# Pattern attention over normalised tokens: more chunks turned in blocks, and a third of the subtraction on ScalarE

## The chip, the cores and the metric

The kernel runs on one core of one Trainium2 chip. The metric is the device time of one execution in microseconds (us), the median of several.

## The reference

x has shape (8, 200, 288, 128): 8 batches of 57600 tokens with 128 channels, float32. Each batch is normalised in 32 groups of 4 channels over all its tokens; a softmax over 128 patterns of the query's products with the pattern keys weighs the patterns, and the result is added to x.

```
pat_k  = pattern @ Wk.T + bk
v      = (x - mean_group(x)) / sqrt(var_group(x) + 1e-5)
qry    = v @ Wq.T + bq
weight = softmax(qry @ pat_k.T / sqrt(128))
out    = x + weight @ pattern
```

## The kernel before

The products before the softmax are folded into one matrix: `A_sb` (128 x 128, set up once) and the constant row `bias_c`. For each batch the normalisation is folded in as well, as `M_sb` (line 460) and `bias_sb` (line 464). So each token tile needs: its x turned so that channels lie on partitions, one product with `M_sb` (logits), a maximum and a subtraction, a turn of the logits, an exponential, and one product with the patterns, whose last column gives the softmax's sum.

Tokens go in chunks of nine tiles of 128 tokens (0.59 MB), 50 chunks a batch. A step or group `g` is three tiles, so a batch has 150 steps and the kernel 1200. In the step loop each engine works on another group, in an order that is fixed in the code:

- TensorE (line 644 on): `turn_x(s)` (line 587), `logits(s-1)`, `turn_logits(s-3)` (line 622), `mix(s-4)` (line 629).
- ScalarE: `evacuate_x(s)` (line 363) copies the turned x out of PSUM; `store` issues the output of a finished chunk; `scale(s-5)` multiplies the mix by the reciprocal of the sum; `exponential(s-3)`.
- VectorE: `largest(g)` (line 466), a reduction for each of three tiles that adds the bias in place and gives the maximum; `shift(g)` (line 473), the subtraction of the maximum from all three tiles in one instruction; `reciprocal(g-3)`; and between these the statistics of the next batch (`pair_stats`, 160 instructions a batch), spread over the steps by `stats_due` from the start points `STATS_FROM`.
- GpSimd adds x and the scaled mix in place (line 353).
- SyncE issues the reads: one loop turn per chunk waits for the chunk's store (line 251), refills its place (`x_sb` is a ring of eight chunks, line 248), reads a chunk of a later batch ahead for the statistics (`load_ahead`, `slab`), and issues block reads.

Each chunk is read twice, once for the statistics (`slab`) and once for the result (`x_sb`); the last ten chunks of a batch are held in `slab` and read once. Some chunks are read a third time in blocks: `in_blocks(w)` (line 176) names them. For these, four transfers of 144 KB (line 298) bring x in rows of 32 channels, placed so that a 32 x 32 block transpose on VectorE (`turn_blocks`, line 487, one instruction a step) makes the turned x that the logits need. TensorE's x turn and ScalarE's evacuation fall away for the three steps of such a chunk. Before, these are every fifth chunk from chunk 16 on, and every second of the last batch. The transposes are made some steps ahead of their use (`turn_step`, line 205), the reads issued `READ_LEAD` chunks ahead.

```
return w >= BLOCKS_FROM and (a % 2 == 0 and a > 0 if b == B - 1 else a % 5 == 3)
...
last = dve.tensor_tensor_reduce(own, own, bias_sb[:, :], 1.0, LOWEST, ALU.add, ALU.max,
                                top[:, g % RING, t:t + 1])
```

Of the kernel before, what the change touches and what calls it, by code (L numbers as in the profile page):

```python
# [5 lines left out]
ALU = mybir.AluOpType  # L6
# [4 lines left out]
P = 128  # L11
# [15 lines left out]
RING = 3  # L27
# [6 lines left out]
RAWS, LAST_RAWS = 2, 4  # L34
READ_LEAD = 9
# [4 lines left out]
STATS_FROM_FIRST = (0, 36, 61, 85, 110, 134)  # L40
RING_READ_LEAD = 3
LOWEST = -3.0e38

TURN_LAG = 3
# [5 lines left out]
STATS_FROM = (0, 29, 55, 81, 108, 134)  # L50
AHEAD_FROM = 6
# [5 lines left out]
def program(nc, x, pattern, Wq, bq, Wk, bk, out):  # L57
# [12 lines left out]
    SPARE = TILES * K  # L70

# [3 lines left out]
    with ExitStack() as ctx:  # L75
# [11 lines left out]
        top = sb("top", [P, RING, TILES])  # L87
# [42 lines left out]
        maxed = sem("maxed")  # L130
        shifted = sem("shifted")
        logits_turned = sem("logits_turned")
# [43 lines left out]
        def in_blocks(w):  # L176

            b, a = divmod(w, CHUNKS)
            return w >= BLOCKS_FROM and (a % 2 == 0 and a > 0 if b == B - 1 else a % 5 == 3)
# [12 lines left out]
        def raw_of(n):  # L192

            i = raw_place(n)[0]
            return raw_sb[:, i, :] if i < RAWS else slab[:, 0, i - RAWS, :]
# [9 lines left out]
        def turn_step(w, i):  # L205

            return w * GROUP_CHUNK + (2 * i - 5 if w >= (B - 1) * CHUNKS else 4 * i - 10)
# [27 lines left out]
        def _(sp):  # L235
# [36 lines left out]
            def load_ahead(b, a):  # L272

                at = a - AHEAD_FROM
# [40 lines left out]
        def _(pool):  # L315
# [27 lines left out]
            for g in range(G):  # L343
                b, k = divmod(g, STEPS)
                if b + 1 < B:
# [4 lines left out]
                    if k == POOL_RSTD_AT:  # L350
                        inverse_std(b + 1)
                wait_group(pool, scaled, g)
# [4 lines left out]
        def _(act):  # L357
# [20 lines left out]

            def exponential(g):
# [13 lines left out]
            for s in range(G + STORE_LAG):  # L393
                if s in turn_number and s >= TURNED_AHEAD:
                    evacuate_x(s)
                if s >= STORE_LAG and (s - STORE_LAG) % GROUP_CHUNK == GROUP_CHUNK - 1:
# [7 lines left out]
        def _(dve):  # L404
# [7 lines left out]
            dve.tensor_scalar(A_sb[:, :], turn_ps[:, 0, 0:K], inv_sqrt_d, None, ALU.mult).then_inc(set_dve, 1)  # L412
            dve.tensor_scalar(bias_c[:, :], turn_ps[:, 0, K:2 * K], inv_sqrt_d, None, ALU.mult).then_inc(set_dve, 1)
# [52 lines left out]
            def largest(g):  # L466
                for t in range(TILES):
                    own = tile(logit_ps, g % BANKS, t)
                    last = dve.tensor_tensor_reduce(own, own, bias_sb[:, :], 1.0, LOWEST, ALU.add, ALU.max,  # L469
                                                    top[:, g % RING, t:t + 1])  # L470
                last.then_inc(maxed, 1)

            def shift(g):
                wait_group(dve, logits_turned, g - RING)
                dve.wait_ge(maxed, g + 1)
                dve.tensor_tensor(shift_sb[:, g % RING, :].rearrange("p (t k) -> p t k", t=TILES),  # L476
# [204 lines left out]
```

## Time and profile before

| | |
|---|---|
| median of 3 runs | 2452.63 us (2448.41 to 2455.84) |
| the profiled execution | 2451.48 us, span 2449.3 us |
| TensorE busy (matmuls) | 2348.3 us, 96% |
| VectorE busy | 2286.1 us, 93% |
| ScalarE busy | 1947.5 us, 80% |
| GpSimd busy | 1230.1 us, 50% |
| moved by DMA | 719.10 MB, mean 294 GB/s |
| granted clock, mean | 0.995 of 2.4 GHz |

In the profile PE is TensorE's matmuls, PEld its weight loads, which run beside them; DVE is VectorE, ACT ScalarE, POOL GpSimd, SP SyncE; SPq and ACTq are the queues on which these issue transfers. L598 is line 598 of the kernel. Busy time is the union of an engine's instructions; neighbours overlap, so an engine's pace is read from the distance between starts rather than from durations.

### The profile page before, as it was taken

The numbers are of one execution on the slowest core, as the hardware profiler recorded it, in microseconds if no ns is written. First come the engines' busy times: TensorE is split into PE (matmuls) and PEld (weight loads), VectorE is DVE, ScalarE is ACT, GpSimd is POOL, SyncE is SP. The second block draws the span as 40 slices with busy tenths as digits, with TensorE's granted clock in tenths as the row PEclk, the third lists the DMA queues.
The fourth block names the chain that finished last, engine by engine and source line by source line (L and its number), as shares of the span: only waits on it lengthen the run. The fifth ranks groups of instructions, "written<-read, shape, count | busy, mean of one in ns | idle before, by whom it ended". The sixth has DMA issues, their size and how long they took to land.

```text
span 2449.3 us, 71044 instructions
## 1 busy us (share of the span) xinstructions
PE 2348.3 (96%) x20853; PEld 2326.5 (95%) x20853; DVE 2286.1 (93%) x11231; ACT 1947.5 (80%) x5728; POOL 1230.1 (50%) x1241
## 2 busy tenths in 40 slices
PE   0699999999999999999999999999999999999998
PEld 0599999999999999999999999999999999999998
DVE  6899999999999999999999999999999999988897
ACT  0487878888888888888888888888788878888887
POOL 0154545555555555555455555555455545555555
PEclk9899999999999999999999999999999999999999
DMA  9789999899979999899997999989999899787995
GB/s 391 291 296 302 333 294 293 252 328 329 328 256 296 320 313 323 250 294 328 323 325 239 315 327 325 300 251 311 321 314 292 264 312 322 230 225 200 272 274 183
DMA packets 587528, 719.10 MB, mean 294 GB/s; under 512 B 443408, under 2 KB 443792, under 8 KB 587152
## 3 DMA queue, kind: packets, MB, share of 16 engines
q1 hardware_dynamic: 528832, 478.42, 66.0%
q10 hardware_dynamic: 58320, 236.15, 24.6%
q8 instruction: 177, 2.90, 0.5%
q14 instruction: 199, 1.63, 0.2%
HBM read 478.54 MB, written 235.93 MB: 292 GB/s over the span
## 4 chain that ended last, share of the span: by engine, by line
PE 90%; DMA 3%; SPq 2%; DVE 2%; issue 1%; ACT 0%; POOL 0%; POOLq 0%; DVEq 0%; ACTq 0%
PE mix_ps L633 32%; PE logit_ps L618 31%; PE turn_ps L626 15%; PE xT_ps L598 11%; SPq L298 2%; DVE stats L423 2%; DMA slab<-in_x_dram 2%; DMA raw_sb<-in_x_dram 1%; SPq L238 0%; DMA out_dram<-x_sb 0%; ACT y_sb L375 0%; DVE shift_sb L476 0%; PE logit_ps L577 0%; ACT prob_sb L382 0%; DVE logit_ps L469 0%
## 5 line engine op out<-in xcount | busy, mean ns | idle before, releaser
L353 POOL TENSOR_TENSOR x_sb<-x_sb,y_sb 128x384 f32<-128x384 f32 x960 | 964.8, 1005 | 877.6 <-ACT y_sb L375 877.6
L375 ACT ACTIVATE y_sb<-mix_ps,rsum 128x128 f32<-128x128 f32 x3600 | 1062.0, 366 | 283.8 <-DVE rsum L485 241.6
L469 DVE CUSTOM_DVE_ANT_0 logit_ps<-logit_ps,bias_sb 128x128 f32<-128x128 f32 x3600 | 939.6, 315 | 82.5 <-PE logit_ps L618 63.7
L633 PE MATMUL mix_ps<-pat_aug,prob_sb 128*128 128x129 f32 x7200 | 1008.0, 276 | 7.4 <-ACT prob_sb L382 3.0
L633 PEld LDWEIGHTS mix_ps<-pat_aug,prob_sb 128*128 128x128 f32 x7200 | 899.2, 192 | 18.4 <-issue 12.4
L618 PE MATMUL logit_ps<-M_sb,xT_sb 128*128 128x128 f32 x5382 | 749.7, 275 | 11.0 <-DVE shift_sb L476 11.0
L618 PEld LDWEIGHTS logit_ps<-M_sb,xT_sb 128*128 128x128 f32 x5382 | 672.8, 192 | 12.2 <-DVE shift_sb L476 12.2
L476 DVE TENSOR_TENSOR shift_sb<-logit_ps,top 128x384 f32<-128x384 f32 x1200 | 643.5, 536 | 18.2 <-DVE top L469 0.9
L423 DVE BATCH_NORM_STATS2 stats<-slab 128x6 f32<-128x360 f32 x1280 | 651.5, 519 | 4.2 <-DMA slab<-in_x_dram 4.2
L382 ACT ACTIVATE prob_sb<-turn_ps 128x384 f32<-128x384 f32 x1200 | 600.6, 500 | 18.2 <-PE turn_ps L626 18.2
L626 PE MATMUL turn_ps<-ident,shift_sb 128*128 128x128 f32 x3600 | 590.4, 273 | 0.0
L368 ACT ACTIVATE xT_sb<-xT_ps 128x384 f32<-128x384 f32 x897 | 443.8, 495 | 122.5 <-PE xT_ps L598 100.7
L469 DVE DVE_READ_ACCUMULATOR2_ANT top<- 128x1 f32 x3600 | 502.0, 139 | 0.0
L626 PEld LDWEIGHTS turn_ps<-ident,shift_sb 128*128 128x128 f32 x3600 | 435.2, 142 | 0.0
L598 PE MATMUL xT_ps<-ident,x_sb 128*128 128x128 f32 x2205 | 361.5, 273 | 0.0
L353 POOL TENSOR_TENSOR slab<-slab,y_sb 128x384 f32<-128x384 f32 x240 | 241.2, 1005 | 226.9 <-ACT y_sb L375 226.9
L598 PEld LDWEIGHTS xT_ps<-ident,x_sb 128*128 128x128 f32 x2205 | 266.2, 142 | 0.0
L485 DVE RECIPROCAL rsum<-mix_ps 128x3 f32<-128x3 f32 x1200 | 201.5, 168 | 3.3 <-PE mix_ps L633 2.3
L618 PE MATMUL logit_ps<-M_sb,raw_sb 128*128 128x128 f32 x1242 | 173.0, 275 | 0.0
L618 PEld LDWEIGHTS logit_ps<-M_sb,raw_sb 128*128 128x128 f32 x1242 | 155.2, 192 | 0.0
L598 PE MATMUL xT_ps<-ident,slab 128*128 128x128 f32 x576 | 97.4, 282 | 54.2 <-DMA slab<-in_x_dram 53.7
L494 DVE STREAM_TRANSPOSE raw_sb<-raw_sb 128x384 f32<-128x384 f32 x201 | 115.1, 573 | 25.5 <-DMA raw_sb<-in_x_dram 25.3
(53 smaller groups left out, 360.6 us busy)
## 6 DMA issues: line engine op xcount, KB each, us to landing
slab<-in_x_dram SPq DMA_DIRECT2D x400, 576.0 KB, 7.5
x_sb<-in_x_dram SPq DMA_DIRECT2D x320, 576.0 KB, 6.0
out_dram<-x_sb ACTq DMA_DIRECT2D x320, 576.0 KB, 5.8
out_dram<-slab ACTq DMA_DIRECT2D x80, 576.0 KB, 4.4
raw_sb<-in_x_dram SPq DMA_DIRECT2D x268, 144.0 KB, 6.3
slab<-in_x_dram SPq DMA_DIRECT2D x96, 144.0 KB, 6.0
Wk_sb<-in_L_conv_Wk_dram ACTq DMA_DIRECT2D x1, 64.0 KB, 4.3
pat_aug<-in_L_conv_pattern_dram ACTq DMA_DIRECT2D x1, 64.0 KB, 5.4
```

The source lines that it names most:

```text
L353: pool.tensor_tensor(group_columns(g), group_columns(g), y_sb[:, g % RING, :], ALU.add).then_inc(added, 1)
L368: act.activation(x_columns(g), xT_ps[:, e % BANKS, 0:TILES * P], ACT.Copy).then_inc(x_cols, 1)
L375: last = act.activation(tile(y_sb, g % RING, t), tile(mix_ps, g % BANKS, t, C, W1), ACT.Copy, scale=rsum[:, g % RING, t:t + 1])
L382: act.activation(prob_sb[:, g % RING, :], turn_ps[:, g % BANKS, 0:TILES * P], ACT.Exp).then_inc(probs, 1)
L423: done = dve.bn_stats(stats[:, group, p, :], view[:, :, :, group, :])
L469: last = dve.tensor_tensor_reduce(own, own, bias_sb[:, :], 1.0, LOWEST, ALU.add, ALU.max, top[:, g % RING, t:t + 1])
L476: dve.tensor_tensor(shift_sb[:, g % RING, :].rearrange("p (t k) -> p t k", t=TILES), logit_ps[:, g % BANKS, 0:TILES * K].rearrange("p (t k ...
L485: dve.reciprocal(rsum[:, g % RING, :], sums).then_inc(recips, 1)
L598: last = pe.transpose(tile(xT_ps, e % BANKS, t), x_now[:, t * C:(t + 1) * C], ident[:, :])
L618: last = pe.matmul(tile(logit_ps, g % BANKS, t), x_columns(g)[:, t * P:(t + 1) * P], M_sb[:, b % 2, :], start=True, stop=True)
L626: last = pe.transpose(tile(turn_ps, g % BANKS, t), tile(shift_sb, g % RING, t), ident[:, :])
L633: last = pe.matmul(tile(mix_ps, g % BANKS, t, W1, W1), tile(prob_sb, g % RING, t), pat_aug[:, :], start=True, stop=True)
```

## The change

More chunks are block chunks: chunks 2, 6, 10, ... of each batch (every fourth) from chunk 16 on, and three of every five in the last batch, whose transposes are spread evenly over its steps and whose block buffers grow from four to six. Block reads are issued ten chunks ahead instead of nine, and the start points of the statistics move earlier by up to three steps. In the first batch the reads ahead start one chunk later.

`A_sb` and `bias_c` are negated, so the reduction looks for the minimum of the negated logits and writes them to `shift_sb` in SBUF. The third tile's minimum goes to the new `low_sb` in SBUF, the other two to spare columns of the logits' PSUM bank. VectorE subtracts for two tiles (256 columns), and ScalarE for the third, as an activation with scale -1 and the minimum as its bias, two steps after the group's step number. TensorE's `turn_logits` waits for both. GpSimd gets a wait for the straight read of a block chunk, which TensorE's turn did before.

```diff
--- before.py
+++ after.py
@@ -31,24 +31,28 @@
 
 BLOCK = 32
 BLOCKS = P // BLOCK
-RAWS, LAST_RAWS = 2, 4
-READ_LEAD = 9
+RAWS, LAST_RAWS = 2, 6
+READ_LEAD = 10
+
+LAST_TURNED = (0, 2, 4)
+LAST_GROUPS = len(LAST_TURNED) * GROUP_CHUNK
 BLOCKS_FROM = 16
 
 
 TURNED_AHEAD = HELD * GROUP_CHUNK
-STATS_FROM_FIRST = (0, 36, 61, 85, 110, 134)
+STATS_FROM_FIRST = (0, 33, 58, 83, 109, 134)
 RING_READ_LEAD = 3
-LOWEST = -3.0e38
-
+HIGHEST = 3.0e38
+
+SHIFT_LAG = 2
 TURN_LAG = 3
 MIX_LAG = 4
 RECIP_LAG = 3
 STORE_LAG = 7
 STORES = HELD + XBUFS
 
-STATS_FROM = (0, 29, 55, 81, 108, 134)
-AHEAD_FROM = 6
+STATS_FROM = (0, 27, 53, 80, 108, 134)
+AHEAD_FROM, AHEAD_FROM_FIRST = 6, 7
 SUM_AT, MEAN_AT, SQUARES_AT, MOMENTS_AT, SCALE_AT = 137, 139, 142, 144, 147
 POOL_VARIANCES_AT, POOL_SQUARES_AT, POOL_RSTD_AT = 133, 136, 141
 NORM_PE, NORM_DVE, NORM_POOL = 3, 9, 4
@@ -68,6 +72,7 @@
     means = PAIRS * 2
     G = B * STEPS
     SPARE = TILES * K
+    TOPS = SPARE + 64
 
     x_chunks = x.rearrange("b h w c -> (b h w c)").rearrange("(n p f) -> n p f", p=P, f=CHUNK_T * C)
     out_chunks = out.rearrange("b h w c -> (b h w c)").rearrange("(n p f) -> n p f", p=P, f=CHUNK_T * C)
@@ -84,7 +89,7 @@
         raw_sb = sb("raw_sb", [P, RAWS, CHUNK_T * C])
         xT_sb = sb("xT_sb", [P, RING, TILES * P])
         shift_sb = sb("shift_sb", [P, RING, TILES * K])
-        top = sb("top", [P, RING, TILES])
+        low_sb = sb("low_sb", [P, RING])
         prob_sb = sb("prob_sb", [P, RING, TILES * P])
         y_sb = sb("y_sb", [P, RING, TILES * C])
         rsum = sb("rsum", [P, RING, TILES])
@@ -128,7 +133,9 @@
         x_cols = sem("x_cols")
         logits_ready = sem("logits_ready")
         maxed = sem("maxed")
+        low_ready = sem("low_ready")
         shifted = sem("shifted")
+        last_shifted = sem("last_shifted")
         logits_turned = sem("logits_turned")
         probs = sem("probs")
         mixed = sem("mixed")
@@ -176,7 +183,7 @@
         def in_blocks(w):
 
             b, a = divmod(w, CHUNKS)
-            return w >= BLOCKS_FROM and (a % 2 == 0 and a > 0 if b == B - 1 else a % 5 == 3)
+            return w >= BLOCKS_FROM and (a % 5 in LAST_TURNED and a > 0 if b == B - 1 else a % 4 == 2)
 
 
         by_blocks = [w for w in range(B * CHUNKS) if in_blocks(w)]
@@ -192,7 +199,7 @@
         def raw_of(n):
 
             i = raw_place(n)[0]
-            return raw_sb[:, i, :] if i < RAWS else slab[:, 0, i - RAWS, :]
+            return raw_sb[:, i, :] if i < RAWS else slab[:, (i - RAWS) // SLAB_CHUNKS, (i - RAWS) % SLAB_CHUNKS, :]
 
         def raw_reader(n):
 
@@ -204,7 +211,10 @@
 
         def turn_step(w, i):
 
-            return w * GROUP_CHUNK + (2 * i - 5 if w >= (B - 1) * CHUNKS else 4 * i - 10)
+            if w < (B - 1) * CHUNKS:
+                return w * GROUP_CHUNK + 4 * i - 10
+            e = (block_number[w] - first_last) * GROUP_CHUNK + i
+            return (B - 1) * STEPS + 1 + e * 5 * GROUP_CHUNK // LAST_GROUPS
 
 
         turns = {turn_step(w, i): (w, i) for w in by_blocks for i in range(GROUP_CHUNK)}
@@ -271,7 +281,7 @@
 
             def load_ahead(b, a):
 
-                at = a - AHEAD_FROM
+                at = a - (AHEAD_FROM if b else AHEAD_FROM_FIRST)
                 if at < 0 or at >= HELD_FROM * SLAB_CHUNKS:
                     return
                 j, i = SLAB_BUFS + at // SLAB_CHUNKS, at % SLAB_CHUNKS
@@ -349,6 +359,11 @@
                         squares(b + 1)
                     if k == POOL_RSTD_AT:
                         inverse_std(b + 1)
+                w = g // GROUP_CHUNK
+                if w in block_number and w % CHUNKS >= HELD and g % GROUP_CHUNK == 0:
+
+                    r = b * AGAIN + w % CHUNKS - HELD
+                    pool.wait_ge(x_loaded[r % XBUFS], (r // XBUFS + 1) * 16)
                 wait_group(pool, scaled, g)
                 pool.tensor_tensor(group_columns(g), group_columns(g), y_sb[:, g % RING, :],
                                    ALU.add).then_inc(added, 1)
@@ -376,6 +391,12 @@
                                           ACT.Copy, scale=rsum[:, g % RING, t:t + 1])
                 last.then_inc(scaled, 1)
 
+            def shift_last(g):
+                act.wait_ge(low_ready, g + 1)
+                own = tile(shift_sb, g % RING, TILES - 1)
+                act.activation(own, own, ACT.Identity, bias=low_sb[:, g % RING:g % RING + 1],
+                               scale=-1.0).then_inc(last_shifted, 1)
+
             def exponential(g):
                 wait_group(act, mixed, g - RING)
                 act.wait_ge(logits_turned, g + 1)
@@ -393,6 +414,8 @@
             for s in range(G + STORE_LAG):
                 if s in turn_number and s >= TURNED_AHEAD:
                     evacuate_x(s)
+                if 0 <= s - SHIFT_LAG < G:
+                    shift_last(s - SHIFT_LAG)
                 if s >= STORE_LAG and (s - STORE_LAG) % GROUP_CHUNK == GROUP_CHUNK - 1:
                     store((s - STORE_LAG) // GROUP_CHUNK)
                 if 0 <= s - MIX_LAG - 1 < G:
@@ -409,8 +432,8 @@
             dve.wait_ge(set_pe, 2)
             dve.tensor_scalar(patkT_sb[:, :], logit_ps[:, 0, 0:K], bk_sb[:, 0:1], None, ALU.add).then_inc(set_dve, 1)
             dve.wait_ge(set_pe, 3)
-            dve.tensor_scalar(A_sb[:, :], turn_ps[:, 0, 0:K], inv_sqrt_d, None, ALU.mult).then_inc(set_dve, 1)
-            dve.tensor_scalar(bias_c[:, :], turn_ps[:, 0, K:2 * K], inv_sqrt_d, None, ALU.mult).then_inc(set_dve, 1)
+            dve.tensor_scalar(A_sb[:, :], turn_ps[:, 0, 0:K], -inv_sqrt_d, None, ALU.mult).then_inc(set_dve, 1)
+            dve.tensor_scalar(bias_c[:, :], turn_ps[:, 0, K:2 * K], -inv_sqrt_d, None, ALU.mult).then_inc(set_dve, 1)
 
             def pair_stats(b, p, group):
 
@@ -463,19 +486,24 @@
                 dve.wait_ge(norm_pe, b * NORM_PE + 3)
                 link(b, 9, dve.tensor_tensor(bias_sb[:, :], logit_ps[:, 0, SPARE:SPARE + K], bias_c[:, :], ALU.add))
 
-            def largest(g):
-                for t in range(TILES):
-                    own = tile(logit_ps, g % BANKS, t)
-                    last = dve.tensor_tensor_reduce(own, own, bias_sb[:, :], 1.0, LOWEST, ALU.add, ALU.max,
-                                                    top[:, g % RING, t:t + 1])
+            def low(g):
+                return logit_ps[:, g % BANKS, TOPS:TOPS + TILES - 1]
+
+            def smallest(g):
+
+                wait_group(dve, logits_turned, g - RING)
+                for t in (TILES - 1, *range(TILES - 1)):
+                    at = low_sb[:, g % RING:g % RING + 1] if t == TILES - 1 else low(g)[:, t:t + 1]
+                    last = dve.tensor_tensor_reduce(tile(shift_sb, g % RING, t), tile(logit_ps, g % BANKS, t),
+                                                    bias_sb[:, :], 1.0, HIGHEST, ALU.add, ALU.min, at)
+                    if t == TILES - 1:
+                        last.then_inc(low_ready, 1)
                 last.then_inc(maxed, 1)
 
             def shift(g):
-                wait_group(dve, logits_turned, g - RING)
                 dve.wait_ge(maxed, g + 1)
-                dve.tensor_tensor(shift_sb[:, g % RING, :].rearrange("p (t k) -> p t k", t=TILES),
-                                  logit_ps[:, g % BANKS, 0:TILES * K].rearrange("p (t k) -> p t k", t=TILES),
-                                  top[:, g % RING, :].unsqueeze(2).broadcast_to((P, TILES, K)),
+                own = shift_sb[:, g % RING, 0:(TILES - 1) * K].rearrange("p (t k) -> p t k", t=TILES - 1)
+                dve.tensor_tensor(own, low(g).unsqueeze(2).broadcast_to((P, TILES - 1, K)), own,
                                   ALU.subtract).then_inc(shifted, 1)
 
             def reciprocal(g):
@@ -528,7 +556,7 @@
                     bias(b)
                 if k == MOMENTS_AT and b + 1 < B:
                     moments(b + 1)
-                largest(g)
+                smallest(g)
                 if g in turns:
                     turn_blocks(*turns[g])
                 early = 0 if g in turns else 1
@@ -622,6 +650,7 @@
             def turn_logits(g):
                 wait_group(pe, probs, g - BANKS)
                 pe.wait_ge(shifted, g + 1)
+                pe.wait_ge(last_shifted, g + 1)
                 for t in range(TILES):
                     last = pe.transpose(tile(turn_ps, g % BANKS, t), tile(shift_sb, g % RING, t), ident[:, :])
                 last.then_inc(logits_turned, 1)
```

The order on VectorE, at a step with a block transpose in the middle of the second batch or later (`ISA` is the reduction and its accumulator read; the names are those of the tiles above). Before:

```order
L469 ISA logit_ps,top<-logit_ps,bias_sb 128x128
L469 ISA top 128x1
L494 STREAM_TRANSPOSE raw_sb<-raw_sb 128x384
L476 TENSOR_TENSOR shift_sb<-logit_ps,top 128x384
L485 RECIPROCAL rsum<-mix_ps 128x3
L423 BN_STATS stats<-slab 128x6
```

And with the change:

```order
L497 ISA shift_sb,logit_ps<-logit_ps,bias_sb 128x128
L497 ISA logit_ps 128x1
L522 STREAM_TRANSPOSE raw_sb<-raw_sb 128x384
L506 TENSOR_TENSOR shift_sb<-logit_ps,shift_sb 128x256
L513 RECIPROCAL rsum<-mix_ps 128x3
L446 BN_STATS stats<-slab 128x6
L497 ISA shift_sb,low_sb<-logit_ps,bias_sb 128x128
L497 ISA low_sb 128x1
```

The transpose keeps its place between reductions and subtraction. The reductions write other tiles, and the subtraction covers 256 columns instead of 384, with the minimum from the logits' bank.

The order on ScalarE, where a step with an x turn is followed by the first step of a block chunk, in the first batch. Before:

```order
L368 ACTIVATE xT_sb<-xT_ps 128x384
L375 ACTIVATE y_sb<-mix_ps,rsum 128x128 x3
L382 ACTIVATE prob_sb<-turn_ps 128x384
L388 DMA out_dram<-x_sb 128x1152
L375 ACTIVATE y_sb<-mix_ps,rsum 128x128 x3
L382 ACTIVATE prob_sb<-turn_ps 128x384
```

And with the change:

```order
L383 ACTIVATE xT_sb<-xT_ps 128x384
L397 ACTIVATE shift_sb<-shift_sb,low_sb 128x128
L390 ACTIVATE y_sb<-mix_ps,rsum 128x128 x3
L403 ACTIVATE prob_sb<-turn_ps 128x384
L397 ACTIVATE shift_sb<-shift_sb,low_sb 128x128
L409 DMA out_dram<-x_sb 128x1152
L390 ACTIVATE y_sb<-mix_ps,rsum 128x128 x3
L403 ACTIVATE prob_sb<-turn_ps 128x384
```

One instruction on `shift_sb` has come into each step, ahead of the store's issue, the scale and the exponential, and behind the evacuation where there is one.

## Rows read from the trace of the kernel before

**Rows 1.** The page's head.

```profile
span 2449.3 us, 71044 instructions
```

**Rows 2.** Stretches by time: length, each engine's busy us (instructions), clock, DMA share, GB/s.

```profile
140.00:432.00 292.00, 284.50 (x2516) 282.66 (x2516) 270.76 (x1346) 235.13 (x692) 148.24 (x149) 0.99 0.91 300
432.00:2170.00 1738.00, 1727.95 (x15459) 1717.30 (x15457) 1661.53 (x8259) 1447.46 (x4253) 906.90 (x911) 1.00 0.93 299
2170.00:2440.00 270.00, 269.85 (x2432) 269.64 (x2430) 240.88 (x1249) 219.72 (x663) 148.24 (x148) 1.00 0.84 233
```

**Rows 3.** The page's chain that ended last, by line.

```profile
PE mix_ps L633 32%; PE logit_ps L618 31%; PE turn_ps L626 15%; PE xT_ps L598 11%; SPq L298 2%; DVE stats L423 2%; DMA slab<-in_x_dram 2%; DMA raw_sb<-in_x_dram 1%; SPq L238 0%; DMA out_dram<-x_sb 0%; ACT y_sb L375 0%; DVE shift_sb L476 0%; PE logit_ps L577 0%; ACT prob_sb L382 0%; DVE logit_ps L469 0%
```

**Rows 4.** TensorE in order of time: start, length, line, operation, tiles.

```profile
819.78 0.83 PE L618 MATMUL logit_ps<-M_sb,xT_sb 128*128 128x128 f32 x6
...
821.45 0.49 PE L598 MATMUL xT_ps<-ident,x_sb 128*128 128x128 f32 x3
821.77 0.83 PE L618 MATMUL logit_ps<-M_sb,xT_sb 128*128 128x128 f32 x6
...
823.44 0.83 PE L618 MATMUL logit_ps<-M_sb,xT_sb 128*128 128x128 f32 x6
```

**Rows 5.** Waits: who waited for whom, us in total, times, longest.

```profile
ACT y_sb L375 <- DVE rsum L485: 241.6, 444, 5.0
...
DVE raw_sb L494 <- DMA raw_sb<-in_x_dram: 25.3, 17, 4.8
...
PEld mix_ps L633 <- issue: 12.4, 36, 0.4
...
DVE stats L423 <- DMA slab<-in_x_dram: 4.2, 5, 2.4
```

**Rows 6.** Groups by line: count, busy us, mean ns, idle before and releaser.

```profile
L375 ACT ACTIVATE y_sb<-mix_ps,rsum 128x128 f32<-128x128 f32 x3600 | 1062.0, 366 | 283.8 <-DVE rsum L485 241.6 <-POOL x_sb L353 6.8 <-POOL slab L353 4.5
L618 PEld LDWEIGHTS logit_ps<-M_sb,xT_sb 128*128 128x128 f32 x5382 | 672.8, 192 | 12.2 <-DVE shift_sb L476 12.2
L476 DVE TENSOR_TENSOR shift_sb<-logit_ps,top 128x384 f32<-128x384 f32 x1200 | 643.5, 536 | 18.2 <-DVE top L469 0.9
L469 DVE DVE_READ_ACCUMULATOR2_ANT top<- 128x1 f32 x3600 | 502.0, 139 | 0.0
L598 PE MATMUL xT_ps<-ident,x_sb 128*128 128x128 f32 x2205 | 361.5, 273 | 0.0
L598 PE MATMUL xT_ps<-ident,slab 128*128 128x128 f32 x576 | 97.4, 282 | 54.2 <-DMA slab<-in_x_dram 53.7
L494 DVE STREAM_TRANSPOSE raw_sb<-raw_sb 128x384 f32<-128x384 f32 x201 | 115.1, 573 | 25.5 <-DMA raw_sb<-in_x_dram 25.3
L464 DVE TENSOR_TENSOR bias_sb<-logit_ps,bias_c 128x128 f32<-128x128 f32 x8 | 2.3, 291 | 3.5 <-PE logit_ps L618 2.5 <-PE logit_ps L584 1.0
```

**Rows 7.** ScalarE in order of time, three places.

```profile
823.06 0.34 ACTq L388 DMA_DIRECT2D out_dram<-x_sb  x1
...
830.90 0.50 ACT L382 ACTIVATE prob_sb<-turn_ps 128x384 f32<-128x384 f32 x1
831.27 0.51 ACT L368 ACTIVATE xT_sb<-xT_ps 128x384 f32<-128x384 f32 x1
...
2258.41 0.49 ACT L368 ACTIVATE xT_sb<-xT_ps 128x384 f32<-128x384 f32 x1 [0.20 <-PE xT_ps L598]
2258.80 0.88 ACT L375 ACTIVATE y_sb<-mix_ps,rsum 128x128 f32<-128x128 f32 x3
```

**Rows 8.** A stretch, the page's DMA queues, and SyncE's longest wait.

```profile
780.00:1000.00 220.00, 218.82 (x1957) 217.28 (x1957) 209.04 (x1041) 182.76 (x538) 115.44 (x116) 1.00 0.97 318
...
q1 hardware_dynamic: 528832, 478.42, 66.0%
q10 hardware_dynamic: 58320, 236.15, 24.6%
...
SPq L248 <- DMA out_dram<-x_sb: 865.8, 185, 11.6
```

## The prediction

> **What bounds the kernel now.** I read the page's head first, then the stretches by time, the chain, TensorE's own order of time, the waits, and last the DMA queues.
>
> The span is 2449.3 us [rows 1]; the profiled execution took 2451.48 us, 1.1 us under the median, and my sum starts from that 2451.5. Up to about 120 us the kernel loads and takes statistics; the change leaves that alone. From 140 us on TensorE is busy for 284.50 of 292, then 1727.95 of 1738, then 269.85 of 270 us, at a granted clock of 0.99 to 1.00 (2.4 GHz) [rows 2]. So TensorE sets the time, and the chain says so too: nearly everything in it is its four matmul groups, the x turn with 11% [rows 3]. VectorE is close behind: 1661.53 of 1738 us, 96% [rows 2]. ScalarE has 1447.46 of 1738, 83%.
>
> The pace: a step with an x turn on TensorE goes from 819.78 to 821.77, 1.99 us; the next one, whose x comes in blocks, from 821.77 to 823.44, 1.67 us. The turn itself lasts from 821.45 to 821.77, 0.32 us [rows 4].
>
> There are holes as well. TensorE's matmul row lacks 17.5 us in the first two stretches of [rows 2], its weight-load row 9.3 + 20.7 = 30 us; matmul ends are modelled, so the loads show better what is lost. The waits name two kinds [rows 5]. In front of the mix 12.4 us in 36 pieces of some 0.34 us: mix stands behind the exponential, that behind ScalarE's scale, and the scale waits 241.6 us in all for VectorE's reciprocal. Where three steps of 1.67 us follow each other, VectorE, which needs about 0.96 of the mean step of 1.95 us (1200 steps in some 2340), 1.87, falls behind by 0.2 us a step. The other kind: 25.3 us in which VectorE waits for block reads that land late, and TensorE's logits then for VectorE.
>
> **The change, part by part.**
>
> *Fewer x turns on TensorE.* Block chunks go from 91 (67 before the last batch, 24 in it) to 109 (80 and 29), so 54 steps lose the x turn. The rows of it are x2205 and x576, 927 steps of three [rows 6]; 873 are left. A turn takes 0.32 us by [rows 4], and 0.29 by the chain (11% of 2449.3 over 927). I take 0.32, since it is a distance between starts: 54 x 0.32 = **-17.3 us** (lower end -15.7).
>
> *VectorE.* It gains 54 block transposes of 573 ns, 31 us. Its subtraction covers 256 columns instead of 384. A tensor operation with a PSUM operand took 536 ns for 384 columns and 291 for 128 [rows 6], so 0.957 ns a column and about 414 ns for 256: 0.122 us less in each of 1200 steps, 147 us. What the trace doesn't show is a reduction whose output goes to SBUF and whose minimum goes to PSUM (two tiles of three). The nearest row is the accumulator read of 139 ns; I bound the change by -0.05 and +0.06 us each, the latter 0.12 us a step, which would eat the gain whole. I take 0, because the instructions keep their shapes. VectorE's step then falls from 1.87 to about 1.78 us (-0.122, +0.026 for transposes in a quarter rather than a fifth of the chunks). In a run of three short steps it falls behind by 0.11 a step instead of 0.2, so most holes before the mix close: about -10 of 12.4 us, at worst 0.
>
> *ScalarE.* It gains 1200 activations of 128 columns that subtract for the third tile, and loses 54 evacuations of 0.49. The nearest row is the scale, 366 ns for 128 columns [rows 6]; three of them in a row take 0.88 [rows 7], so 0.26 from start to start and 0.77 until the next instruction can start. From exponential to evacuation it is 0.37, from evacuation to scale 0.39 [rows 7]. A full step thus takes 0.77 + 0.37 + 0.39 = 1.53 before and 1.79 after, or at most 1.90 (0.26 or a whole 0.366), against 1.99; a short one 0.77 + 0.39 + 0.26 = 1.42, at most 1.53, against 1.67. The store's issue, 0.34 us each third step [rows 7], adds at most 0.11 a step. So it fits, with 0.1 us to spare at 0.26, and the cost on the path is nothing; with the whole 0.366 and no issue hidden the cover is just gone, which is a rival below. The new wait stands at the head of its step: it needs the first reduction of a group that TensorE finished a step earlier, and behind it queue the scale and the exponential. TensorE turns the same group one step later, so its second wait finds the result there.
>
> *Reads.* 18 more chunks are read a second time in blocks, 72 more issues on SyncE's queue; it waits 865.8 us for stores at one line alone [rows 8], and an issue of 1.1 to 1.3 us hides in that. The DMA engines are another matter. The stores cost 24.6% of the span for 400 chunks, 1.51 us each; if the 720 straight reads cost the same, 91 block reads have the rest of the 66.0%, 5.85 us each [rows 8]. That is the upper end. The lower comes from comparing stretches: 0.97 of 220 us where each chunk has two reads and a store [rows 8] (about 112 straight transfers and 7 in blocks), 0.84 of 270 us in the last batch [rows 2] (some 84 and 22); both are met by about 1.65 us straight and 4 us in blocks. Two more block chunks a batch therefore ask for 8 to 12 us, where 3% of some 240 us are left. I take 4 and let the ring of eight chunks carry the rest: reads are issued eight chunks before their use. Against that stands the earlier issue of block reads, ten chunks instead of nine, one chunk (5.9 us) more for waits that lasted 25.3/17 = 1.5 us. I book **-8 us** for the logits' holes (12.2 us of weight loads waited for VectorE's subtraction [rows 6]) and **+4 us** for statistics that start one to three steps earlier and find their slab late (4.2 us now [rows 5]; bounds 0 and +15).
>
> *Negation, semaphores, the GpSimd wait, the last batch's schedule.* Two constants change sign in set-up. GpSimd's wait is for a chunk whose straight read was issued eight chunks ago; GpSimd is idle for almost half the span behind ScalarE. In the last batch VectorE has no statistics (240.88 of 270 us [rows 2]), so three chunks in five fit.
>
> Sum: 2451.5 - 17.3 - 10 - 8 + 4 = **2420 us**. Its own range is 2406 (every weight-load hole closes: 2451.5 - 17.3 - 30 = 2404, about) to 2430 (only half of the stalls go, reads cost 10).
>
> **The rivals.**
>
> *VectorE is not relieved.* If the reductions cost 0.04 us more each, 0.12 a step, the stalls stay: 2451.5 - 17.3 = 2434 us. For it: no row shows such a reduction. Against: shapes and operand count stay.
>
> *ScalarE becomes the bound.* If the third tile's subtraction doesn't overlap its neighbours and the store's issue isn't hidden, a full step takes 1.90 + 0.11 = 2.01 against 1.99: 873 x 0.02 = 17 us, which gives back the 17.3, and no hole closes, since mix stands behind the exponential: 2451 us, no difference. Against it: three scales overlap in every step.
>
> *The DMA engines become the bound*, the side on which it is slower. At 5.85 us a block chunk, the stretch of a batch in which three transfers per chunk run asks for 12 us more with 7 us free: each of six and a half batches gets 5 us longer instead of 2 shorter, +32 us; in the last, 5 x 5.85 = 29 us more find 0.16 x 270 = 43 us free [rows 2], and it keeps its gain of 15 x 0.32 = 5 us. That is 2451.5 + 32 - 5, about 2480. It decides from the point at which block reads cost more than 7/2.05 = 3.5 us and the lag of a batch (5 us) exceeds what the ring and the load-light stretch between batches take up. For it: share 0.97. Against: SyncE still spends most of its time waiting for stores, so loads aren't queued up for lack of engines; and the same straight read comes out at 1.51 or 1.65 us, so the busy share is no fixed amount of work. The Trainium skill (DMA: Bandwidth & Descriptors, "Why small descriptors are slow (HBM only)") speaks against the change here: small pieces from HBM carry a fixed overhead per packet, so the bytes understate them. By bytes alone the 18 chunks would cost 27 us of all 16 engines, and this rival would go; by the rows they cost 72 to 105, so on the rule the trace agrees, with 4 to 5.85 us for bytes that take 1.51 straight.
>
> **How the numbers follow.** A measurement can tell about 0.3%, 7.4 us, from no change. My forecast has 0.62, VectorE not relieved 0.17, ScalarE 0.09, DMA 0.12. The first two are faster, 0.79; ScalarE's case is the same, 0.09, with 0.01 of the DMA's case, 0.10; slower 0.11. Range: 2406 to 2446, which takes in the first two with their spread and the half of ScalarE's case in which half of the store's issue stays hidden (2443); the rest of it and the DMA case are left out, 0.17.
>
> **What would show it.** Right: 873 steps of x turns, TensorE at 97%; holes before the mix under 5 us; VectorE down to about 93 to 94% in the middle batches, its subtraction at about 0.41 us; ScalarE at 93 to 98% busy without being waited for; block-read waits under 10 us. Wrong: TensorE's weight loads waiting for the exponential more than 20 us (ScalarE), statistics waiting for slabs more than 30 us, or DMA at 1.0 over whole batches (DMA); the reduction rows over 350 ns (VectorE).

## The result and the profile after

The changed kernel takes 2397.43 us (median of 4 runs, 2397.09 to 2398.24) against 2452.8 us: a ratio of 0.9776, 95% interval 0.9759 to 0.9793. That is 55.4 us less, where 32 were forecast, and it lies below the range (2406 to 2446). The direction and the bound were right, the size was not.

The page's head, the first of its engine totals and its queues, after:

```profile
span 2395.2 us, 71987 instructions
...
PE 2310.2 (96%) x20691; PEld 2300.8 (96%) x20691; DVE 2145.0 (90%) x11285; ACT 2187.2 (91%) x6874; POOL 1227.4 (51%) x1241
...
q1 hardware_dynamic: 612928, 489.04, 69.3%
q10 hardware_dynamic: 58320, 236.15, 25.4%
```

The stretches by time (columns as in [rows 2]):

```profile
140.00:432.00 292.00, 292.00 (x2632) 291.87 (x2632) 266.27 (x1420) 278.59 (x875) 154.87 (x156) 1.00 0.98 314
432.00:2120.00 1688.00, 1688.00 (x15202) 1687.09 (x15201) 1540.09 (x8208) 1607.76 (x5052) 896.41 (x901) 1.00 0.97 310
2120.00:2390.00 270.00, 268.86 (x2416) 268.18 (x2414) 226.59 (x1273) 251.50 (x812) 150.96 (x152) 1.00 0.90 245
```

From 140 us on TensorE's matmul row has no gap: 292.00 of 292, then 1688.00 of 1688 us, where 17.5 us were missing before; its weight loads miss 0.13 + 0.91 us, where 30 were missing. VectorE went from 96% to 91% of the middle stretch (1540.09 of 1688), ScalarE from 83% to 95%. TensorE is the bound still, now without holes.

The groups by line that answer to [rows 6] (CUSTOM_DVE_ANT_0 is VectorE's reduction, DVE_READ_ACCUMULATOR2_ANT its accumulator read):

```profile
L390 ACT ACTIVATE y_sb<-mix_ps,rsum 128x128 f32<-128x128 f32 x3600 | 1054.5, 369 | 62.0 <-DVE rsum L513 53.0 <-POOL x_sb L368 1.1 <-POOL slab L368 0.4
...
L497 DVE CUSTOM_DVE_ANT_0 shift_sb<-logit_ps,bias_sb 128x128 f32<-128x128 f32 x3600 | 895.3, 298 | 197.8 <-PE logit_ps L646 192.3 <-DVE dev L468 1.7
...
L662 PEld LDWEIGHTS mix_ps<-pat_aug,prob_sb 128*128 128x128 f32 x7200 | 898.2, 192 | 2.2 <-ACT y_sb L390 0.6 <-issue 0.4
...
L397 ACT ACTIVATE shift_sb<-shift_sb,low_sb 128x128 f32<-128x128 f32 x1200 | 484.1, 403 | 13.8 <-DVE low_sb L497 13.8
L506 DVE TENSOR_TENSOR shift_sb<-logit_ps,shift_sb 128x256 f32<-128x256 f32 x1200 | 483.0, 403 | 5.5
...
L497 DVE DVE_READ_ACCUMULATOR2_ANT logit_ps<- 128x1 f32 x2400 | 338.5, 141 | 0.0
L626 PE MATMUL xT_ps<-ident,x_sb 128*128 128x128 f32 x2052 | 335.8, 273 | 0.0
...
L522 DVE STREAM_TRANSPOSE raw_sb<-raw_sb 128x384 f32<-128x384 f32 x240 | 143.8, 599 | 0.0
L497 DVE DVE_READ_ACCUMULATOR2_ANT low_sb<- 128x1 f32 x1200 | 98.7, 82 | 0.0
L626 PE MATMUL xT_ps<-ident,slab 128*128 128x128 f32 x567 | 94.5, 280 | 55.3 <-DMA slab<-in_x_dram 53.7 <-ACT x_sb L383 0.7
```

Two groups of the kernel before, which [rows 6] does not have:

```profile
L469 DVE CUSTOM_DVE_ANT_0 logit_ps<-logit_ps,bias_sb 128x128 f32<-128x128 f32 x3600 | 939.6, 315 | 82.5 <-PE logit_ps L618 63.7
...
L633 PEld LDWEIGHTS mix_ps<-pat_aug,prob_sb 128*128 128x128 f32 x7200 | 899.2, 192 | 18.4 <-issue 12.4 <-ACT y_sb L375 4.2
```

2052 + 567 transposes are 873 steps of three, 54 fewer. The subtraction takes 403 ns for 256 columns (414 worked out), and the reductions 298 ns on the mean (315 in the kernel before). The block transpose takes 599 ns instead of 573. ScalarE's subtraction takes 403 ns, more than the 366 ns taken for it. Weight loads for the mix are idle for 2.2 us, 18.4 before.

The waits that answer to [rows 5]:

```profile
DVE shift_sb L497 <- PE logit_ps L646: 192.3, 500, 1.9
...
ACT y_sb L390 <- DVE rsum L513: 53.0, 187, 0.9
...
DVE stats L446 <- DMA slab<-in_x_dram: 4.5, 6, 2.7
...
PEld logit_ps L646 <- DVE shift_sb L506: 1.1, 2, 0.7
```

VectorE's wait for block reads is gone (no idle time before its transposes), ScalarE waits 53.0 us instead of 241.6 for the reciprocal, and VectorE now waits 192.3 us for TensorE: it has become the one that waits. The statistics' wait for their slabs is 4.5 us, as good as before (4.2).

### The profile page after: what moved, and what is told of

It is laid out like the page before. It is cut to its first block, busy times and chain, and to the rows that moved or that the text cites. A ratio compares the mean times of both kernels' runs of the same rounds, so it can differ in the third digit from the quotient of the medians.

```text
span 2395.2 us, 71987 instructions
## 1 busy us (share of the span) xinstructions
PE 2310.2 (96%) x20691; PEld 2300.8 (96%) x20691; DVE 2145.0 (90%) x11285; ACT 2187.2 (91%) x6874; POOL 1227.4 (51%) x1241
## 3 DMA queue, kind: packets, MB, share of 16 engines
q1 hardware_dynamic: 612928, 489.04, 69.3%
q10 hardware_dynamic: 58320, 236.15, 25.4%
## 4 chain that ended last, share of the span: by engine, by line
PE 95%; DVE 2%; DMA 2%; SPq 0%; issue 0%; POOL 0%; ACT 0%; POOLq 0%; DVEq 0%; ACTq 0%
PE mix_ps L662 34%; PE logit_ps L646 34%; PE turn_ps L655 16%; PE xT_ps L626 12%; DVE stats L446 2%; DMA slab<-in_x_dram 2%; SPq L248 0%; PE logit_ps L605 0%; PE logit_ps L612 0%; DVE shift_sb L497 0%; ACT y_sb L390 0%; PE logit_ps L599 0%; POOLq L80 0%; POOL x_sb L368 0%; POOL spread L344 0%
## 5 line engine op out<-in xcount | busy, mean ns | idle before, releaser
L497 DVE CUSTOM_DVE_ANT_0 shift_sb<-logit_ps,bias_sb 128x128 f32<-128x128 f32 x3600 | 895.3, 298 | 197.8 <-PE logit_ps L646 192.3
L646 PE MATMUL logit_ps<-M_sb,xT_sb 128*128 128x128 f32 x5058 | 703.0, 275 | 0.0
L646 PEld LDWEIGHTS logit_ps<-M_sb,xT_sb 128*128 128x128 f32 x5058 | 631.3, 192 | 0.0
L397 ACT ACTIVATE shift_sb<-shift_sb,low_sb 128x128 f32<-128x128 f32 x1200 | 484.1, 403 | 13.8 <-DVE low_sb L497 13.8
L506 DVE TENSOR_TENSOR shift_sb<-logit_ps,shift_sb 128x256 f32<-128x256 f32 x1200 | 483.0, 403 | 5.5
L383 ACT ACTIVATE xT_sb<-xT_ps 128x384 f32<-128x384 f32 x843 | 414.5, 492 | 53.0 <-PE xT_ps L626 10.5
L497 DVE DVE_READ_ACCUMULATOR2_ANT logit_ps<- 128x1 f32 x2400 | 338.5, 141 | 0.0
L626 PE MATMUL xT_ps<-ident,x_sb 128*128 128x128 f32 x2052 | 335.8, 273 | 0.0
L646 PE MATMUL logit_ps<-M_sb,raw_sb 128*128 128x128 f32 x1476 | 205.4, 275 | 0.0
L646 PEld LDWEIGHTS logit_ps<-M_sb,raw_sb 128*128 128x128 f32 x1476 | 184.5, 192 | 0.0
```

Source lines behind the costliest of these rows:

```text
L383: act.activation(x_columns(g), xT_ps[:, e % BANKS, 0:TILES * P], ACT.Copy).then_inc(x_cols, 1)
L397: act.activation(own, own, ACT.Identity, bias=low_sb[:, g % RING:g % RING + 1], scale=-1.0).then_inc(last_shifted, 1)
L497: last = dve.tensor_tensor_reduce(tile(shift_sb, g % RING, t), tile(logit_ps, g % BANKS, t), bias_sb[:, :], 1.0, HIGHEST, ALU.add, ALU.min ...
L506: dve.tensor_tensor(own, low(g).unsqueeze(2).broadcast_to((P, TILES - 1, K)), own, ALU.subtract).then_inc(shifted, 1)
L626: last = pe.transpose(tile(xT_ps, e % BANKS, t), x_now[:, t * C:(t + 1) * C], ident[:, :])
L646: last = pe.matmul(tile(logit_ps, g % BANKS, t), x_columns(g)[:, t * P:(t + 1) * P], M_sb[:, b % 2, :], start=True, stop=True)
```

## The experiments

Theory A was that VectorE's load made the stalls; theory B, that late block reads did. Three kernels of a first series take one part of the change alone or leave one out, a fourth takes out the additional block chunks. All were timed beside the kernel before, whose median was 2451.79 us there. Of each edit the lines that matter are shown, without their indentation.

**The softmax part alone** (reductions, subtraction and ScalarE's third tile as in the change, all else as before):

```diff
-largest(g)
+smallest(g)
+shift_last(s - SHIFT_LAG)
```

> Only the softmax part of the change (negated constants, minimum written to SBUF, ScalarE subtracting the third tile); block chunks, read lead and statistics as before. Theory A (VectorE was the cause of the stalls: relieved of 128 columns a step it no longer falls behind): all of the roughly 36 us of stalls go, about 2416 us, and weight loads wait under 5 us in all. Theory B (late block reads were the cause): they stay, about 2445 to 2452 us. Both share it: about 2433 us, with the holes before the mix gone and those before the logits left (12 us of weight loads waiting for VectorE's subtraction).

2439.43 us, ratio 0.9944 (0.9923 to 0.9965): 12.4 us, 6 us short of what was expected if both theories hold. Its weight loads:

```profile
L643 PEld LDWEIGHTS logit_ps<-M_sb,xT_sb 128*128 128x128 f32 x5382 | 673.2, 192 | 15.3 <-DVE shift_sb L503 15.3
...
L659 PEld LDWEIGHTS mix_ps<-pat_aug,prob_sb 128*128 128x128 f32 x7200 | 900.1, 192 | 5.0 <-ACT y_sb L387 2.5 <-issue 1.3
```

The holes before the mix shrink from 18.4 to 5.0 us, those before the logits stay, at 15.3 us. So A holds for the former and not for the latter.

**The read lead alone:**

```diff
-READ_LEAD = 9
+READ_LEAD = 10
```

> The kernel before with one number changed: block reads issued ten chunks ahead instead of nine. Theory A: nothing changes, 2448 to 2453 us. Theory B: the late reads are gone (VectorE's 25.3 us of waits for them under 5 us) and most of 36 us with them, 2416 to 2425 us. Both: 2433 to 2440 us, with the 36 holes before the mix left.

2431.14 us, ratio 0.9907 (0.9888 to 0.9926): 20.7 us, from one number, and 2 us more than was expected if both hold. Its waits, and the weight loads of the mix:

```profile
PEld mix_ps L633 <- issue: 11.7, 34, 0.4
...
DVE raw_sb L494 <- DMA raw_sb<-in_x_dram: 0.3, 1, 0.3
```

```profile
L633 PEld LDWEIGHTS mix_ps<-pat_aug,prob_sb 128*128 128x128 f32 x7200 | 898.7, 192 | 13.9 <-issue 11.7 <-ACT y_sb L375 1.3
```

The wait for block reads went from 25.3 to 0.3 us; 34 of the 36 small holes before the mix are still there. B holds for those before the logits, and it is the larger part. The four executions of this kernel lie within 1.2 us; those of the kernel before, beside it, scatter over 12 us.

**The change without its softmax part** (109 block chunks, lead of ten, new start points; reductions and subtraction as before):

```diff
-smallest(g)
+largest(g)
-pe.wait_ge(last_shifted, g + 1)
```

> The change without its softmax part: 109 block chunks, lead of ten, new start points of the statistics, but maximum and subtraction on VectorE alone as before. Theory A: 18 us fewer by the x turns, stalls stay or grow since VectorE has 54 transposes more and less time: 2430 to 2445 us. Theory B: equal to the change, 2397 to 2402 us. Both: 2410 to 2425 us.

2416.42 us, ratio 0.9848 (0.9829 to 0.9867), so 19.0 us slower than the change. The holes before the mix are back:

```profile
L644 PEld LDWEIGHTS mix_ps<-pat_aug,prob_sb 128*128 128x128 f32 x7200 | 897.7, 192 | 17.4 <-issue 13.0 <-ACT y_sb L386 1.1
```

17.4 us against 2.2 account for 15 of the 19. They are also 3.5 us more than the 13.9 with the lead alone: with more block chunks there are more short steps.

**The change with the old 91 block chunks** (and the old times and four buffers of the last batch):

```diff
-(a % 5 in LAST_TURNED and a > 0 if b == B - 1 else a % 4 == 2)
+(a % 2 == 0 and a > 0 if b == B - 1 else a % 5 == 3)
```

> The change with the old choice of block chunks (91 instead of 109, every second in the last batch with its old times and four buffers). What 54 x turns are worth with nothing else in the way: 54 x 0.33 = 18 us, so 2415 us. If the additional block chunks cost something in DMA time, it is less than 18 us slower than the change; if ScalarE's evacuations hold TensorE, more.

2415.70 us, ratio 0.9845 (0.9826 to 0.9864): the additional chunks are worth 18.3 us, 0.34 us for each of 54 turns, with nothing taken off for their DMA time. Without the softmax part (2431.14 with the lead alone, 2416.42 in the run above) they are worth 14.7, as the holes before the mix take 3.5 back.

So the parts are 18.3 us for the chunks and 36.1 for lead and softmax part together (20.7 and 12.4 when alone). They support each other, so what each costs when it is left out adds up to more than the whole. A second series asks what each limit leaves over; the kernel before ran at 2452.98 us beside it.

**The change with the old lead:**

```diff
-READ_LEAD = 10
+READ_LEAD = 9
```

> The change with block reads issued nine chunks ahead instead of ten, all else as in the change. Theory B (late block reads cost what the lead alone gave back, 20.7 us): 2413 to 2424 us, with weight loads waiting 10 to 16 us for VectorE's subtraction and short stretches at the lower clock behind the longest waits. Rival (a VectorE with room to spare absorbs late reads): under 2405 us.

2461.16 us (2449.15 to 2477.33), ratio 1.003 (1.000 to 1.006): 64 us slower than the change, three times what was expected, and the whole gain gone.

```profile
DVE raw_sb L522 <- DMA raw_sb<-in_x_dram: 61.5, 30, 6.4
...
PEld logit_ps L646 <- DVE shift_sb L506: 34.6, 17, 5.1
```

In the profiled execution (the fastest of ten, span 2447.2 us) 30 transposes wait 61.5 us for their reads, 2.1 us on the mean where it was 1.5. Beside the softmax part alone, which has the lead of nine and the old chunks (2439.43), the additional chunks cost 22 us instead of saving 18. They pay only with the earlier issue.

**The change with the old start points of the statistics:**

```diff
-STATS_FROM = (0, 27, 53, 80, 108, 134)
+STATS_FROM = (0, 29, 55, 81, 108, 134)
```

(and likewise for the first batch, with the old start of its reads ahead.)

> The change with the old start points of the statistics and the old start of the reads ahead in the first batch. The two measured parts and the x turns already make up nearly all of the gain, so these should be worth little: 2396 to 2400 us. Rival (VectorE falls behind near the end of a batch when the statistics start later, or slabs came late and start points cure it): 2402 to 2412 us, with holes before the mix in the late steps of batches.

2397.85 us, ratio 0.978 (0.975 to 0.981): no difference to the change (0.4 us).

**Two tiles of three on ScalarE:**

```diff
-own = tile(shift_sb, g % RING, TILES - 1)
-act.activation(own, own, ACT.Identity, ...)
+for i in range(2):
+    own = tile(shift_sb, g % RING, 1 + i)
+    last = act.activation(own, own, ACT.Identity, ...)
```

> The change with ScalarE subtracting for two tiles of three instead of one. It measures how much room ScalarE has left at 91% busy. If a further 0.29 us a step between starts finds no room (ScalarE's full step then 2.1 to 2.2 us against TensorE's 2.0, its short one 1.7 to 1.85 against 1.67): 2480 to 2600 us, with ScalarE over 97% busy and TensorE waiting for the exponential. If the busy share overstates ScalarE's load, as neighbours overlap: 2395 to 2410 us.

2513.66 us, ratio 1.0254 (1.0222 to 1.0286). ScalarE is the bound there; the middle stretch and the wait in front of the mix:

```profile
432.00:2120.00 1688.00, 1673.87 (x14456) 1620.27 (x14455) 1361.23 (x7822) 1688.00 (x5642) 852.51 (x855) 1.00 0.94 297
```

```profile
PEld mix_ps L664 <- issue: 41.9, 101, 0.4
```

It is busy for 1688.00 of 1688 us. 116 us over 1200 steps are 0.10 us a step: of the 0.26 to 0.29 us that a second subtraction needs from start to start, ScalarE had 0.16 to 0.19 to give. By this estimate the change leaves it about that much of a mean step of 1.9 us.

**Every third chunk in blocks**, with a third buffer:

```diff
-a % 4 == 2
+a % 3 == 2
-RAWS, LAST_RAWS = 2, 6
+RAWS, LAST_RAWS = 3, 6
```

> The change with every third chunk in blocks before the last batch (107 there instead of 80) and a third block buffer. TensorE as the bound: 81 x turns fewer at 0.33 us, 27 us, so 2370 us. The DMA engines as the bound (four more block chunks a batch at 4 to 5.85 us where 3% of 240 us were free): 2420 to 2480 us, with statistics and transposes waiting for transfers. In between if the ring of eight chunks carries part of it.

2433.99 us, ratio 0.9933 (0.9911 to 0.9955): 37 us slower than the change although 81 more turns are gone. The loaded stretch of a batch, and the waits:

```profile
780.00:1000.00 220.00, 214.16 (x1895) 212.02 (x1894) 196.48 (x1043) 198.89 (x630) 113.83 (x115) 0.99 1.01 326
```

```profile
DVE raw_sb L522 <- DMA raw_sb<-in_x_dram: 46.7, 23, 4.8
PEld logit_ps L646 <- DVE shift_sb L506: 39.8, 20, 4.1
```

The same stretch of the change:

```profile
780.00:1000.00 220.00, 220.00 (x1985) 219.94 (x1984) 199.56 (x1066) 209.60 (x660) 117.14 (x118) 1.00 0.99 318
```

With a DMA share of 0.99 TensorE loses nothing there (220.00 of 220), with 1.01 it loses 5.8 us of 220 in matmuls. Whether it was capacity or the time of issue, the next series asked (the kernel before: 2453.66 us).

**Every third chunk with a lead of twelve:**

```diff
-READ_LEAD = 10
+READ_LEAD = 12
```

> Every third chunk in blocks with three buffers, as in the run that came to 2434 us, but with a lead of twelve instead of ten. What stopped that one? DMA capacity (its share was 1.01 in the loaded stretch): a longer lead changes little, 2420 to 2440 us. Only the time of issue: the late reads go and the 27 us of x turns come through, 2370 to 2385 us.

2443.22 us (2435.69 to 2447.55), ratio 0.9947 (0.9926 to 0.9968): no faster than with ten, and just above the 2420 to 2440 expected for capacity. The wait has only moved:

```profile
DVE stats L446 <- DMA slab<-in_x_dram: 64.4, 13, 9.9
...
PEld logit_ps L646 <- DVE shift_sb L506: 51.2, 10, 8.6
```

Now block reads go ahead and the statistics wait 64.4 us for their slabs. So an earlier issue alone does not help: the reads are too many for what carries them. That need not be the DMA engines. SyncE issues all reads one after the other, and it is full as well. Its wait for stores and the four issues of one block chunk, in the change:

```profile
SPq L258 <- DMA out_dram<-x_sb: 714.1, 140, 10.3
...
880.60 6.75 SPq L308 DMA_DIRECT2D raw_sb<-in_x_dram  x4
```

The same at every third chunk, with the lead of ten:

```profile
SPq L258 <- DMA out_dram<-x_sb: 200.7, 47, 11.6
...
873.66 14.06 SPq L308 DMA_DIRECT2D raw_sb<-in_x_dram  x4
```

Added up over the stretch from 780 to 1000 us, SyncE's issues take 112 of 220 us in the change and 205 and 201 in the two runs at every third chunk; a block read's issue takes 1.77 us on the mean of the whole run, then 2.49 and 2.50. Issues may take longer because the engines are full, or SyncE may be the limit itself: no run has the block reads issued from another engine, so this stays open.

**The change with a lead of eleven:**

```diff
-READ_LEAD = 10
+READ_LEAD = 11
```

> The change with block reads issued eleven chunks ahead instead of ten. If ten is just enough for every fourth chunk (TensorE has no hole left to close): 2396 to 2400 us, no difference. Rival (an earlier read waits for its buffer, whose reader is eight chunks before, and holds the reads queued behind it on SyncE): 2402 to 2420 us, with SyncE waiting for TensorE's logits longer than 12 us.

2397.63 us, ratio 0.976 (0.9727 to 0.9793), no difference: at every fourth chunk ten is enough. SyncE waits longer for its block buffers, as the rival had it (30.9 us, 12.4 in the change), but it costs nothing.

**One more block chunk where the DMA engines have room:**

```diff
-else a % 4 == 2)
+else a % 4 == 2 or a == 48)
```

(and three block buffers, which were not run alone.)

> The change with one more block chunk a batch, chunk 48, where no reads ahead for the statistics run (DMA share 0.6 to 0.8 there), and a third block buffer. Seven chunks, 21 x turns at 0.33 us: 7 us faster than the change, 2390 us. If DMA time were short over the whole batch, not only in the loaded stretch: 2398 us or more.

2392.71 us (2392.33 to 2393.53), ratio 0.9741 (0.9708 to 0.9774): 4.7 us faster than the change, of 7 expected, with ranges that don't touch. It is the fastest kernel here.

**And chunk 0 as well:**

```diff
-else a % 4 == 2 or a == 48)
+else a % 4 == 2 or a in (0, 48))
```

> As the run with chunk 48, and chunk 0 of batches 1 to 6 in blocks as well: 13 chunks in the light stretch, 39 x turns at 0.33 us, 13 us faster than the change: 2384 to 2386 us. If reads then come late, since three block chunks lie two apart: 2395 us or more, with transposes waiting for transfers.

2414.36 us, ratio 0.9822 (0.9780 to 0.9864), 17 us slower than the change: a miss on the first expectation and a hit on the second. Transposes wait again:

```profile
DVE raw_sb L522 <- DMA raw_sb<-in_x_dram: 31.8, 8, 5.0
```

8 waits of 4 us on the mean. Six of them stand before the first transpose of chunk 0 and two before that of chunk 2, the third and fourth of four block chunks (46, 48, 0, 2) that lie two apart. The run with chunk 48 alone has 2.1 us of such waits. The buffers' turn (the third buffer back is then six chunks ago) is not the cause, as SyncE waits 12.7 us in all for a block buffer, 12.4 in the change. That leaves reads that crowd, by elimination.

## Why the prediction fell short

**The bound and the x turns** were right: 54 x 0.32 = 17.3 us forecast, 18.3 measured by taking the chunks out. What failed are three terms of the sum.

**"I book -8 us for the logits' holes" is the step that failed most.** The lead alone gave 20.7 us, 12.7 more. The 12.2 us of idle weight loads were read as the whole loss, and then only two thirds of it were booked, with no row for the rest. What a late read costs is more than the hole, and the trace of before shows it. TensorE and VectorE in order of time at one of them:

```profile
181.65 0.83 PE L618 MATMUL logit_ps<-M_sb,xT_sb 128*128 128x128 f32 x6
...
186.12 0.58 DVE L494 STREAM_TRANSPOSE raw_sb<-raw_sb 128x384 f32<-128x384 f32 x1 [4.75 <-DMA raw_sb<-in_x_dram]
...
187.20 0.94 PE L618 MATMUL logit_ps<-M_sb,xT_sb 128*128 128x128 f32 x6 [3.39 <-DVE shift_sb L476]
...
188.74 1.44 PE L633 MATMUL mix_ps<-pat_aug,prob_sb 128*128 128x129 f32 x6 [0.28 <-ACT prob_sb L382]
...
190.61 1.49 PE L618 MATMUL logit_ps<-M_sb,xT_sb 128*128 128x128 f32 x6
```

VectorE's transpose waits 4.75 us, TensorE's logits 3.39. Then the clock is lower: matmul groups that take 0.83 us take 1.44 and 1.49. The granted clock by stretches (the column ahead of the DMA share; 0.50 is 1.2 instead of 2.4 GHz):

```profile
189.00:192.00 3.00, 3.00 (x16) 3.00 (x16) 2.02 (x10) 2.35 (x8) 1.29 (x2) 0.50 1.01 409
...
180.00:200.00 20.00, 16.33 (x131) 15.88 (x129) 13.88 (x67) 12.36 (x36) 7.24 (x8) 0.91 0.91 296
330.00:350.00 20.00, 16.57 (x134) 16.34 (x133) 14.60 (x74) 12.81 (x39) 7.58 (x8) 0.91 0.94 308
```

0.91 of 20 us in each of the two: 1.8 us lost there on top of each hole, 3.6 us in all. And of the 18.4 us of holes before the mix only 13.9 are left with the lead of ten (idle of the mix's weight loads in that run), so 4.5 us of them followed from late reads too. 12.2 + 4.5 + 3.6 = 20.3 us, beside 20.7 measured (19.9 between the two profiled executions, from which these rows are).

The run with the old lead, which this account was not made from, bears it out. Its weight loads:

```profile
L646 PEld LDWEIGHTS logit_ps<-M_sb,xT_sb 128*128 128x128 f32 x5058 | 635.1, 193 | 33.7 <-DVE shift_sb L506 33.7
...
L662 PEld LDWEIGHTS mix_ps<-pat_aug,prob_sb 128*128 128x128 f32 x7200 | 901.8, 192 | 9.0 <-ACT y_sb L390 6.0
```

33.7 us before the logits, 9.0 - 2.2 = 6.8 more than in the change before the mix, and a mean granted clock of 0.993 over 2447.2 us instead of 0.997 over 2395.2, some 10 us: together about 50 of the 52 us between the two spans.

**"About -10 of 12.4 us" for the holes before the mix** took the one releaser's share from the waits. The group's idle time was 18.4 us, and leaving the softmax part out of the change costs 19.0: 15.2 of it are holes before the mix (17.4 against 2.2), 1.4 are before the logits, and the rest is not placed. The mechanism, a VectorE that falls behind in runs of three short steps, is borne out: the holes go when it is relieved (18.4 to 5.0), most stay when only the lead changes (13.9), and 33 of the 36 holes in that run's trace stand some 7 us behind the last x turn, when three short steps have gone by.

**"+4 us" for statistics that find their slabs late**: 4.5 us of waits against 4.2, and the old start points make 0.4 us of difference. It should have been 0.

**The lower end of the range**, 2404 to 2406, was the sum with every weight-load hole closed. It left out the time that TensorE loses at the lower clock, which no idle row shows. With the two 1.8 us above it is 2400.6, and the profiled execution took 2397.1. The start makes up half of the rest, as the changed kernel's second mix starts at 107.01 instead of 108.68 us: the six logits matmuls at 103 us take 0.94 us instead of 1.65, at the higher clock. No run shows that the change did that.

**The rivals.** VectorE not relieved: its reductions got shorter, not longer. ScalarE as the bound: not here, but by the run with two tiles some 0.16 to 0.19 us a step away. (The 2443 us of its half case does not follow from its own terms: 1.90 + 0.055 is under 1.99, so the x turns' gain would have stayed.) The DMA engines: not here, but near. At every third chunk the reads become the limit, in the engines or in SyncE's queue; at a lead of nine they come late, which a lead of ten cures. Its price was too high. The queues of the run with 91 block chunks, which has the same lead as the change:

```profile
q1 hardware_dynamic: 528832, 478.42, 66.5%
q10 hardware_dynamic: 58320, 236.15, 25.1%
```

That is of 2413.1 us, beside 69.3% and 25.4% of 2395.2 in the change: 18 chunks took 58 us more of the engines, 3.2 us each. Other pairs give 2.3 (the lead of eleven against that run) to 4.0 (without the softmax part, against the lead alone): at the lower end (4) or below it, far from 5.85. The "3% free" was no limit either: the stretch runs at 0.99 without a hole. And the "issue of 1.1 to 1.3 us" is nearer a median: the 364 block reads of the kernel before took 1.88 us on the mean, which SyncE's 714 us of waiting in the change still hid. The Trainium skill's rule on small descriptors (DMA: Bandwidth & Descriptors, "Why small descriptors are slow (HBM only)") holds in direction, as 2.3 to 4.0 us for bytes that take 1.51 straight show.

## What to carry to other kernels

Sum up an idle group by its own idle time rather than by one releaser's line, and where a wait lasts some microseconds look at the granted clock right behind it: here 1.8 us came on top of a hole of 3.4. When work is moved onto transfers, test the lead of their issue first; here one number was worth about as much as either of the larger edits, and without it the two together gave nothing. An engine at 95% or a DMA share of 0.99 isn't yet the bound; a run that adds a known amount of work to it shows how far it is. And where transfers become the limit, look at the queue that issues them as well as at the engines.

## What was not expected of the hardware

The block transpose of 128 x 384 took 599 ns instead of 573 with unchanged operands. It goes with the softmax part: 597 ns where only that is changed, 571 where all but that is; why is not shown. The accumulator read took 82 ns for the first tile of a group, whose target is in SBUF, and 141 ns for the two with a target in PSUM; before, all three went to SBUF and took 139. And two holes of 3.4 us in TensorE's work were followed by a stretch at half the clock (1.2 instead of 2.4 GHz), while holes of 0.34 us, and the two others before the logits in that trace (2.1 and 1.9 us), were not. The length alone does not tell: in the run with the old lead holes of 2.0 and 2.2 us were followed by one.
